# Counting edge pairs by a sort on the chip, and three tables of row sums, in an eight-block graph network

## The chip, the cores and the metric

The kernel runs on one core of a Trainium2 chip. The metric is device time in microseconds (us) of one launch. The engines are PE (TensorE: matmuls and transposes; PEld is its weight load), DVE (VectorE), ACT (ScalarE), POOL (GpSimd, which here issues the indirect DMAs) and SP (SyncE, which issues the plain DMAs). They run side by side and meet at semaphores. SBUF is the memory on the core, 128 partitions wide; PSUM holds PE's results; the tables lie in DRAM.

## What is computed

Four layers, each a graph block and a feed-forward block with a residual. There are N = 2500 nodes of D = 256 values, one list of 42,500 edges (list 1) for the graph blocks, and a second list of 131,072 edges (list 2) for the attention that gates the third layer's feed-forward block.

```python
def block_l0_gnn(x):                       # list 1
    msg = relu(x[src] + edge_attr @ We + be)
    agg = segment_sum(msg, dst, N)
    return relu(batchnorm((x + agg) @ W + b))
x = x + l0_gnn(layernorm(x));  x = x + experts(8, layernorm(x))          # soft gates
x = x + gcn(layernorm(x));     x = x + experts(6, layernorm(x), top=2)
x = x + gat(relu(gcn(layernorm(x))))                                     # list 1
x = x + experts(4, layernorm(x), top=2, scores=gat4(list 2))             # 4 heads, list 2
x = x + dot_attention8(layernorm(x)); x = x + experts(8, layernorm(x), top=2)
```

Wherever an aggregation runs over edges after layer 0, the kernel uses dense tables: entry (s, d) of `pairs1` (2500 x 2500, 25 MB in DRAM) is the number of times that the edge s to d occurs in list 1, `pairs2` the same for list 2. An edge of list 2 whose end lies beyond node 2499 is dropped.

## The kernel before

Every engine has a program written by hand; at the end of a stage SP, ACT, PE and DVE meet (`stage_end`), POOL does not. 2500 nodes lie as 20 tiles of 125 partitions. The stages in order are: setup; the edge stage (`edges_*`); the end of the first gnn (`gin_*`); the experts of layer 0 (`experts_*` with "l0e"); GCN and experts of layer 1; GCN, neighbour maxima ("l2m") and attention ("l2c") on list 1; the experts of layer 2 as far as they don't need their gate ("early"); neighbour maxima ("l2h", `nbmax_*`) and attention ("l2j") on list 2, called the fourth gnn's below; then layer 3.

**Edge stage.** List 1 is worked in 340 columns of 125 edges, four columns a group, 85 groups. For a column POOL gathers the source rows (L810), PE adds them to the edge's own product (L632), ACT takes the relu, DVE compares the column's destinations with each other (L725) so that PE can add up rows of the same node, ACT keeps the sums (L669), and POOL adds them to one of two tables in DRAM in turn by an indirect DMA with addition (L823). An addition waits until the one before it on the same table has landed. Beside this PE spreads the keys (source * 2500 + destination) over all partitions (L505, L515) and DVE compares each key with the others of its batch (L527 for list 1, L545 for list 2): this gives an element's count in the batch and its rank, and elements that are not the first of their key are sent to spare entries behind the table. List 2 is coded up to column 704 here, and the rest, 320 columns, between the products of the layer 0 experts, whose loop is written out for that.

**Pair counts.** A column of counts goes to DRAM by one indirect DMA of 4-byte elements, 340 for list 1 and 1024 for list 2, all at line L760. Since a key may come again in another batch these add to what is there; only the first batch of a table is written plainly, and a batch waits until the ones before it on its table have landed. 132 of list 1 are issued between POOL's edge instructions, from column 112 on; the other 1232 follow in `pairs_pool`, those of list 2 in turn on two `pairs2` tables. SP waits for them at L2573 (list 1, ahead of layer 1) and at L2589 (list 2, ahead of "l2h"). SP also writes zeros to the three tables during the edge stage, 25 stores each.

**Readers.** `gin_sp` loads both tables of sums, `gin_dve` adds them (L871). "l2h" loads a block of rows of both `pairs2` tables (at L188, as every plain load), PE transposes and adds them in PSUM, ACT keeps them, DVE takes maxima (L1706). "l2j" runs 100 steps of 125 x 500 pairs: DVE computes three heads' scores (L2032), POOL adds the fourth (L2020), ACT takes exponentials, PE adds the two tables' counts into PSUM by two matmuls with the identity (`count`, L1924), and DVE multiplies four heads' exponentials by the count (L2038) for PE's value product (L1934).

## Time and profile before

| what | us |
|---|---|
| median of three runs (lowest, highest) | 6114.23 (6103.04, 6123.57) |
| the run that was profiled | 6106.91 |
| its span | 6105.1 |
| busy in the span: PE, DVE | 4911.4, 3790.3 |
| busy in the span: POOL, ACT | 3154.4, 1630.8 |
| L760 on POOL, 1364 instructions | 2148.0 |
| DMA traffic | 523.44 MB |

In the rows below a line such as L760 is a line of the kernel before. A group names its line, engine, operation, result and operands, their shapes where asked for, and the count; behind the bar stand its busy time, the mean of one in ns, and the idle time of the engine just before them with what ended it ("issue" is time in which the engine waited for nothing that the profile shows). Times of a timeline are from the beginning of the span, and like instructions in a row are joined (x3).

### The profile page before, as it was taken

The page shows a single profiled execution, that of the slowest core. Times are in us where ns is not written, and L with a number is a line of the kernel's source. Part 1 is how long each engine was busy: PE and PEld are TensorE (multiplying, and loading weights), DVE is VectorE, ACT ScalarE, POOL GpSimd, SP SyncE. Part 2 cuts the span into 40 slices and gives each one's busy share as a digit, 9 for nine tenths or more (in the row PEclk, how much of TensorE's full clock was granted, in tenths as well). Part 3 has the DMA queues.
Part 4 walks back from the last instruction along what each step waited for, and adds up shares of the span by engine and source line. Part 5 has one row for each costly group of instructions (what it writes and reads, how often), then busy time and mean ns, then how long its engine had stood idle before and what let it go on. Part 6 is the DMA issues. An engine that isn't in the chain of part 4 may idle for free.

```text
span 6105.1 us, 70206 instructions
## 1 busy us (share of the span) xinstructions
PE 4911.4 (80%) x23433; PEld 2942.6 (48%) x23497; DVE 3790.3 (62%) x7229; ACT 1630.8 (27%) x2765; POOL 3154.4 (52%) x2151
## 2 busy tenths in 40 slices
PE   5766676666999888989569798577766999999999
PEld 3544444434555665567456555573223333222266
DVE  6797668876786311120325500599996998777744
ACT  2111111112222102210232221127772002666521
POOL 5778888887888788887878877102220000000000
PEclk8888777777999988999778799789998999999999
DMA  7767666665544795569899776984433011222200
GB/s 189 156 141 138 122 129 121 128 97 65 11 11 13 73 92 16 18 52 115 107 142 109 55 76 57 161 178 122 112 102 78 25 29 28 81 82 82 79 11 28
DMA packets 557251, 523.44 MB, mean 86 GB/s; under 512 B 262297, under 2 KB 488531, under 8 KB 555816
## 3 DMA queue, kind: packets, MB, share of 16 engines
q1 hardware_dynamic: 295560, 427.91, 32.0%
q0 software_dynamic: 260352, 90.13, 24.7%
q8 instruction: 164, 2.69, 0.2%
q14 instruction: 147, 1.20, 0.1%
q10 hardware_dynamic: 1028, 1.52, 0.1%
HBM read 365.58 MB, written 153.75 MB: 85 GB/s over the span
## 4 chain that ended last, share of the span: by engine, by line
POOL 33%; PE 23%; issue 16%; DVE 14%; DMA 9%; SPq 5%; ACT 1%; DVEq 0%; ACTq 0%; POOLq 0%
POOL pairs L760 29%; PE PS L2391 6%; PE PS L2228 5%; DVE MXS L2269 4%; DVE WORK L2032 4%; SPq L188 4%; DMA pairs<-PAIR_CNT,PAIR_IDX 3%; DVE XT L545 3%; DMA WORK<-x_table,WORK 3%; POOL sums L823 2%; PE PS L1058 2%; PE PS L1030 2%; DMA sums<-WORK,XT 2%; POOL WORK L810 2%; PE PS L2249 2%
## 5 line engine op out<-in xcount | busy, mean ns | idle before, releaser
L760 POOL DMA_INDIRECT pairs<-PAIR_CNT,PAIR_IDX x1364 | 2148.0, 1575 | 514.1 <-issue 471.7
L545 DVE SCALAR_TENSOR_TENSOR XT<-PS,ROWS 128x1024 f32<-128x1024 f32 (+1 forms) x704 | 694.0, 1048 | 164.7 <-PE PS L515 148.4
L823 POOL DMA_INDIRECT sums<-WORK,XT x340 | 532.1, 1565 | 172.2 <-issue 94.6
L2462 DVE SCALAR_TENSOR_TENSOR WORK<-WORK 125x1000 f32<-125x1000 f32 x400 | 462.1, 1197 | 152.8 <-ACT WORK L2430 152.1
L632 PE MATMUL PS<-WORK,IDENT 125*125 125x256 f32 x680 | 277.0, 497 | 272.3 <-DMA WORK<-x_table,WORK 271.6
L2228 PE MATMUL PS<-ROWS 32*125 32x500 f32 x3200 | 451.1, 633 | 28.9 <-DVE MXS L2269 19.2
L2269 DVE TENSOR_REDUCE MXS<-PS 125x4 f32<-125x2000 f32 x200 | 438.8, 2235 | 22.1 <-PE PS L2249 18.1
L2430 ACT ACTIVATE WORK<-PS 125x1000 f32<-125x1000 f32 x400 | 380.0, 1002 | 239.4 <-PE PS L2379 239.4
L675 ACT ACTIVATE WORK<-PS 125x256 f32<-125x256 f32 x340 | 131.0, 385 | 1157.4 <-PE PS L632 1157.4
L2020 POOL TENSOR_TENSOR WORK<-WORK,ROWS 125x500 f32<-125x500 f32 x100 | 126.0, 1260 | 603.3 <-ACT WORK L1984 603.3
L1706 DVE CUSTOM_DVE_ANT_0 ROWS<-ROWS 125x1250 f32<-125x1250 f32 x200 | 281.2, 1457 | 246.5 <-ACT ROWS L1692 246.4
L810 POOL DMA_INDIRECT WORK<-x_table,WORK x340 | 342.6, 1008 | 128.1 <-issue 88.7
L1672 PE MATMUL PS<-IDENT,WORK 125*125 125x125 f32 x1920 | 260.4, 305 | 179.9 <-DMA WORK<-pairs 90.8
L1058 PE MATMUL PS<-WORK 128*125 128x256 f32 x1760 | 398.6, 380 | 3.8 <-ACT WORK L1127 3.8
L1030 PE MATMUL PS<-XT,WORK 128*128 128x500 f32 x880 | 394.8, 592 | 6.1 <-ACT WORK L1127 2.6
L515 PE MATMUL PS<-ROWS 128*128 128x512 bf16 x704 | 245.6, 470 | 170.2 <-DVE XT L545 153.0
L1058 PEld LDWEIGHTS PS<-WORK 128*125 128x125 f32 x1760 | 330.5, 188 | 86.6 <-issue 35.4
L545 DVE SCALAR_TENSOR_TENSOR ROWS<-PS,ROWS 128x512 f32<-128x512 f32 (+1 forms) x320 | 297.5, 985 | 119.5 <-PE PS L515 119.5
L1449 PE MATMUL PS<-Y,WORK 125*125 x1600 | 355.5, 386 | 10.9 <-DMA WORK<-pairs 10.9
L1672 PEld LDWEIGHTS PS<-IDENT,WORK 125*125 125x125 f32 x1920 | 254.6, 220 | 185.9 <-DMA WORK<-pairs 93.8
L1449 PEld LDWEIGHTS PS<-Y,WORK 125*125 125x125 f32 x1600 | 306.2, 192 | 64.8 <-issue 17.4
L632 PEld LDWEIGHTS PS<-WORK,IDENT 125*125 125x125 f32 x680 | 150.0, 239 | 359.0 <-DMA WORK<-x_table,WORK 335.4
(338 smaller groups left out, 7932.0 us busy)
## 6 DMA issues: line engine op xcount, KB each, us to landing
WORK<-pairs SPq DMA_DIRECT2D x400, 218.8 KB
pairs<-ROWS SPq DMA_DIRECT2D x75, 976.6 KB, 7.2
WORK<-pairs SPq DMA_DIRECT2D x48, 1093.8 KB
WORK<-pairs SPq DMA_DIRECT2D x80, 546.9 KB
pairs<-PAIR_CNT,PAIR_IDX POOLq DMA_INDIRECT x1364
WORK<-pairs SPq DMA_DIRECT2D x40, 382.8 KB
XT<-pairs SPq DMA_DIRECT2D x12, 1093.8 KB
mask_t<-ROWS SPq DMA_DIRECT2D x40, 273.4 KB
```

The source lines that it names most:

```text
L545: dve.scalar_tensor_tensor(junk[:, slot:slot + width // SUPER, :].rearrange("p a n -> p (a n)"), PS[:, bank + (0 if both else h):bank + (2 ...
L632: pe.matmul(PS[0:P, 2 + k % 2, 0:D], IDENT[0:P, 0:P], GATH[0:P, k % 8, :], start=False, stop=True).then_inc(sem("edge_added"), 1)
L760: pool.indirect_dma_start(table, bass.IndirectOffsetOnAxis(idx[:, n:n + 1], 0), cnt[:, n:n + 1], None, compute_op=op).then_inc(sem(done), 16)
L810: pool.indirect_dma_start(GATH[:, k % 8, :], None, x_table, bass.IndirectOffsetOnAxis(SRCI[:, k:k + 1], 0)).then_inc(sem(f"gathered{k % 8} ...
L823: pool.indirect_dma_start(sums[c], bass.IndirectOffsetOnAxis(SROW[:, k:k + 1], 0), SUMMED[:, k % 8, :], None, compute_op=ALU.add).then_inc ...
L1030: ins = pe.matmul(PS[:, m, 0:CH], w1[:, k, m * 128:(m + 1) * 128], XT[:, k, c * CH:(c + 1) * CH], start=k == 0, stop=k == 1)
L1058: ins = pe.matmul(PS[0:P, 6 + j // 2, (j % 2) * D:(j % 2 + 1) * D], h, w3[:, k, :], start=k == 0, stop=k == kk - 1)
L1449: ins = pe.matmul(sums_of(j), TABLE_IN[u][0:P, j * P:(j + 1) * P], Y256[:, ds(i * TABLES + u, 1), :], start=False, stop=False, skip_group_ ...
L1672: ins = pe.matmul(PS[0:P, 3 * b + j // 4, j % 4 * P:(j % 4 + 1) * P], bufs[m % len(bufs)][c][0:P, j, b * P:(b + 1) * P], IDENT[0:P, 0:P], ...
L2228: ins = pe.matmul(PS[0:P, banks[g], 0:CH], HT[group(g), m, t * P:(t + 1) * P], HT[group(g), m, c * CH:(c + 1) * CH], start=True, stop=last)
L2269: dve.tensor_reduce(MXS[:, at:at + G4], PS[0:P, b:b + G4, 0:CH], AX, ALU.max).then_inc(sem("l3m_read"), 1)
L2462: dve.scalar_tensor_tensor(E3[q % 8], E3[q % 8], 1.0, A3[n % 4][0:P].unsqueeze(1).to_broadcast([P, 2, CH]), ALU.min, ALU.mult).then_inc(se ...
```

## The change

The keys of each list are sorted as a whole. List 1 lies as 128 x 512 keys, list 2 as 128 x 1024, filled up with a key that is larger than all. The sort is a bitonic network: a step within the partitions is a minimum and a maximum on DVE (`exchange`), and a level of steps across partitions is done on the transposed keys, which PE turns into PSUM and ACT copies back. Directions are kept by changing signs of keys. Each engine's part is a generator that is advanced four steps a group (DVE) or one step a column (PE, ACT, three steps ahead), both lists in turn; the two lists need about 196 and 209 of the 340 steps. From the sorted keys DVE marks where a key differs from the next, finds by a scan where its run began, and so has the count of each distinct key at the last element of its run. That element gets the key as its index, all the others an index of their own among 131,072 spare entries behind the table. So no entry is written twice, and `put_count` writes without addition and without waiting for an earlier one: 333 columns for list 1 and 1024 for list 2, all in `pairs_pool`, behind the edge stage. There is one `pairs2` table, and 50 stores of zeros instead of 75.

The sums of rows go to three tables in turn instead of two. The experts of layer 0 lose the key work and become a loop. "l2h" reads one table. "l2j" loads one table, six steps deep, has no `count` on PE, and DVE reads the count from SBUF.

```diff
--- before.py
+++ after.py
 RANK = 1024
+SPARE_KEYS = 128 * 1024
+NO_KEY = float(PAIRS + SPARE_KEYS)
 GR = 4
 SUPER = 4
+WIDTH = (512, 1024)
+USED1 = -(-E1 // WIDTH[0])
+SCATTERS1 = -(-E1 // 128)
...
-        sums = [dram(f"sums{c}", [N + 128, AGG]) for c in range(2)]
+        sums = [dram(f"sums{c}", [N + 128, AGG]) for c in range(3)]
...
+        def halves(v, j):
+            v = v.rearrange("p (h q j) -> p h q j", q=2, j=j)
+            return v[:, :, 0, :], v[:, :, 1, :]
+
+        def levels(l):
+
+            free = WIDTH[l].bit_length() - 1
+            for a in range(1, free + 8):
+                yield a, max(0, a - free), min(a, free)
+
+        def sort_dve(dve, l):
+
+            st, width = Steps(dve, f"sort{l}"), WIDTH[l]
+            keys, spare = EXCHANGED[l]
+            places, changes, starts, cross = PLACES[l], CHANGES[l], STARTS[l], CROSS[l]
+            prev, following, carried = (SIDE[:, l, q:q + 1] for q in range(3))
+            free, turns = width.bit_length() - 1, 0
+
+            def turned():
+                st.wait()
+                dve.sem_inc(sem(f"sort{l}_ready"), 1)
+
+            def exchange(j):
+                st.wait()
+                first, second = halves(keys, j)
+                low, high = halves(spare, j)
+                st.go(dve.tensor_tensor(low, first, second, ALU.min))
+                st.go(dve.tensor_tensor(high, first, second, ALU.max))
...
+                yield
+                if across:
+                    turned()
+                    yield
+                    yield
+                    keys, spare, turns = spare, keys, turns + 1
+                    dve.wait_ge(sem(f"sort{l}_kept"), turns)
+                    for b in reversed(range(across)):
+                        exchange(2 ** b)
+                        keys, spare = spare, keys
+                        yield
+                    turned()
+                    yield
+                    yield
+                    keys, spare, turns = spare, keys, turns + 1
+                    dve.wait_ge(sem(f"sort{l}_kept"), turns)
+                for b in reversed(range(within)):
+                    exchange(2 ** b)
+                    keys, spare = spare, keys
+                    yield
+
...
+            st.wait()
+            st.go(dve.tensor_tensor_scan(starts, spare, spare, 0.0, ALU.max, ALU.max))
...
+            if l == 1:
+                st.go(dve.scalar_tensor_tensor(PAIR_IDX[:], keys, PAIRS - 1.0, places, ALU.add, ALU.add))
...
+            def blocks(v):
+                pe.wait_ge(sem(f"sort{l}_ready"), turns + 1)
+                for b in range(width // 128):
+                    ins = pe.transpose(PS[:, SORT_BANKS[l] + b // 4, b % 4 * 128:(b % 4 + 1) * 128],
+                                       v[:, b * 128:(b + 1) * 128], IDENT[:])
+                ins.then_inc(sem(f"sort{l}_turned"), 1)
...
+        def sort_act(act, l):
...
+                        act.wait_ge(sem(f"sort{l}_turned"), turns)
+                        banks = slice(SORT_BANKS[l], SORT_BANKS[l] + width // 512)
+                        act.activation(spare.rearrange("p (b n) -> p b n", n=512), PS[:, banks, :], ACT.Copy
+                                       ).then_inc(sem(f"sort{l}_kept"), 1)
+                        yield
...
+        AHEAD = 3
+
+        def advance(sorts, count=1):
+            for q in range(count):
+                for s in sorts:
+                    next(s, None)
...
-            for c in range(2):
+            for c in range(3):
...
-                done = 3 * ZP - len(zeros)
-                due = -(-3 * ZP * g // (NG - 6))
+                done = 2 * ZP - len(zeros)
+                due = -(-2 * ZP * g // (NG - 6))
...
                     if j == 2 and g + 1 < NG:
                         dst_rows(g + 1)
-                    if g == 1 and j == 0:
-                        pe.wait_ge(sem("keys_ready"), 1)
-                    for p in pairs_of(g)[j // 2:j // 2 + 1]:
-                        key2_rows(pe, p, j % 2, 6 + j % 2)
-                    if j == 3:
-                        if g:
-                            pe.wait_ge(sem("keys1_coded"), GR * g)
-                        key1_rows(pe, g)
                     if k:
                         sum_of(k - 1)
                     pe.wait_ge(sem(f"gathered{k % 8}"), 16 * (k // 8 + 1))
                     pe.matmul(PS[0:P, 2 + k % 2, 0:D], IDENT[0:P, 0:P], GATH[0:P, k % 8, :],
                               start=False, stop=True).then_inc(sem("edge_added"), 1)
+                    advance(sorts, 1 if k else 1 + AHEAD)
...
                 if k >= 8:
-                    act.wait_ge(sem(f"rows_added{k % 2}"), 16 * ((k - 8) // 2 + 1))
+                    act.wait_ge(sem(f"rows_added{(k - 8) % 3}"), 16 * ((k - 8) // 3 + 1))
...
-                st.wait()
-                if g:
-                    finish(g - 1, True)
...
-                for p in pairs_of(g):
-                    for h in range(2):
-                        key2_codes(dve, p, h, JUNK_EARLY, 6)
-                    coded += 1
-                key1_codes(dve, g)
-            dve.wait_ge(sem("keys1_coded"), GR * NG)
-            dve.wait_ge(sem("keys_coded"), PAIR_OF * coded)
-            finish(NG - 1, False)
-            st.wait()
-            finish(NG - 1, True)
+                advance(sorts, GR)
...
+        def put_count(pool, table, done, idx, cnt):
+            pool.indirect_dma_start(table, bass.IndirectOffsetOnAxis(idx, 0), cnt, None,
+                                    compute_op=ALU.bypass).then_inc(sem(done), 16)
...
             def add(k):
-                c = k % 2
+                c = k % 3
...
-                if k >= 2:
-                    pool.wait_ge(sem(f"rows_added{c}"), 16 * (k // 2))
+                if k >= 3:
+                    pool.wait_ge(sem(f"rows_added{c}"), 16 * (k // 3))
...
             for k in range(K1):
                 add(k)
                 if k + 8 < K1:
                     gather(k + 8)
-                if k == FIRST1:
-                    pool.wait_ge(sem("zeroed1"), 16 * (ZP + 1))
-                for n in range(pairs, max(0, EARLY1 * (k + 1 - FIRST1) // (K1 - FIRST1))):
-                    add_pair1(pool, n)
-                    pairs += 1
-            assert pairs == EARLY1
...
-                for c in range(2):
+                for c in range(3):
...
-                dve.wait_ge(sem(f"gin_sums{c}"), 2 * LOADED)
-                st.step(dve.tensor_tensor(SUMS_T[0][:, four(c)], SUMS_T[0][:, four(c)], SUMS_T[1][:, four(c)], ALU.add))
+                dve.wait_ge(sem(f"gin_sums{c}"), 3 * LOADED)
+                for q in (1, 2):
+                    st.step(dve.tensor_tensor(SUMS_T[0][:, four(c)], SUMS_T[0][:, four(c)], SUMS_T[q][:, four(c)], ALU.add))
...
         def pairs_pool(pool):
 
-            pool.wait_ge(sem("zeroed2"), 16 * 2 * (ZP + 1))
...
+            pool.wait_ge(sem("zeroed1"), 16 * ZP)
+            pool.wait_ge(sem("pairs_coded"), 1)
+            for n in range(SCATTERS1):
+                put_count(pool, pairs1, "pairs_added", PAIR1_IDX[:, n % 4, n // 4:n // 4 + 1],
+                          PAIR1_CNT[:, n % 4, n // 4:n // 4 + 1])
+            pool.wait_ge(sem("zeroed2"), 16 * ZP)
+            pool.wait_ge(sem("pairs2_coded"), 1)
+            for n in range(K2):
+                put_count(pool, pairs2, "pairs2_added", PAIR_IDX[:, n:n + 1], PAIR_CNT[:, n:n + 1])
+            pool.wait_ge(sem("pairs_added"), 16 * SCATTERS1)
+            pool.wait_ge(sem("pairs2_added"), 16 * K2)
...
-            if s == "l0e":
-                for i in range(E // 2):
-                    pair_of_experts(i)
-            else:
-                with pe.Fori(0, E // 2) as i:
-                    pair_of_experts(i)
+            with pe.Fori(0, E // 2) as i:
+                pair_of_experts(i)
...
-        J_IN = [[flat(WORK, (2 * u + c) * CH, CH) for c in range(2)] for u in range(3)]
+        J_DEEP = 6
...
-            for table, to in zip(pairs2, J_IN[n % 3]):
-                spread(sp, f"l2j_at{n % 3}", to, rows_of(table)[t:t + 1, :, c * CH:(c + 1) * CH]
-                       .rearrange("t p n -> p (t n)"))
+            spread(sp, f"l2j_at{n % J_DEEP}", J_IN[n % J_DEEP], rows_of(pairs2)[t:t + 1, :, c * CH:(c + 1) * CH]
+                   .rearrange("t p n -> p (t n)"))
...
                     outs_ahead(sp)
-                sp.wait_ge(sem("l2j_counted"), n - 2)
+                sp.wait_ge(sem("l2j_prob"), n - J_DEEP + 1)
...
-            def count(n):
-                pe.wait_ge(sem(f"l2j_at{n % 3}"), 2 * LOADED * (n // 3 + 1))
...
-                    ins = pe.matmul(PS[0:P, COUNT_BANKS[n % 2], 0:CH], IDENT[0:P, 0:P], J_IN[n % 3][q][0:P],
-                                    start=q == 0, stop=q == 1)
...
             def prob(n):
                 dve.wait_ge(sem("l2j_exp"), 4 * n + 4)
-                dve.wait_ge(sem("l2j_counted"), n + 1)
+                dve.wait_ge(sem(f"l2j_at{n % J_DEEP}"), LOADED * (n // J_DEEP + 1))
                 dve.scalar_tensor_tensor(J_E[n % 3], J_E[n % 3], 1.0,
-                                         PS[0:P, COUNT_BANKS[n % 2], 0:CH].unsqueeze(1).to_broadcast([P, 4, CH]),
+                                         J_IN[n % J_DEEP][0:P].unsqueeze(1).to_broadcast([P, 4, CH]),
                                          ALU.min, ALU.mult).then_inc(sem("l2j_prob"), 1)
...
             idle(sp)
             early_sp(sp, ("L2_ffn_W1", "L2_ffn_W2"), "L2_ffn_b2")
-            for c in range(2):
-                sp.wait_ge(sem(f"pairs2_added{c}"), 16 * ADDED2[c])
-            nbmax_ahead(sp, "l2h", pairs2)
-            nbmax_sp(sp, "l2h", pairs2, False)
...
+            nbmax_sp(sp, "l2h", [pairs2], False)
+            for n in range(J_DEEP):
...
```

## Rows read from the trace of the kernel before

**Rows 1.** The page, part 4: the chain that ended last, by line.

```profile
POOL pairs L760 29%; PE PS L2391 6%; PE PS L2228 5%; DVE MXS L2269 4%; DVE WORK L2032 4%; SPq L188 4%; DMA pairs<-PAIR_CNT,PAIR_IDX 3%; DVE XT L545 3%; DMA WORK<-x_table,WORK 3%; POOL sums L823 2%; PE PS L1058 2%; PE PS L1030 2%; DMA sums<-WORK,XT 2%; POOL WORK L810 2%; PE PS L2249 2%
```

**Rows 2.** Groups of POOL, edge stage: count, busy, mean ns, idle and its releasers.

```profile
L823 POOL DMA_INDIRECT sums<-WORK,XT x340 | 532.1, 1565 | 172.2 <-issue 94.6 <-DMA sums<-WORK,XT 38.2 <-ACT WORK L669 29.6
L810 POOL DMA_INDIRECT WORK<-x_table,WORK x332 | 333.7, 1005 | 101.2 <-issue 86.9 <-PE PS L632 11.0 <-DMA sums<-WORK,XT 2.4
L760 POOL DMA_INDIRECT pairs<-PAIR_CNT,PAIR_IDX x132 | 203.8, 1544 | 40.6 <-issue 40.6
```

**Rows 3.** Timeline of SP: start, us, instruction.

```profile
1426.15 0.84 SPq L188 DMA_DIRECT2D Y<-sums  x2
...
2059.24 187.84 SPq L188 DMA_DIRECT2D WORK<-pairs  x80
...
3848.36 15.74 SPq L188 DMA_DIRECT2D WORK<-pairs  x8
```

**Rows 4.** Waits of SP's queue: us in all, how often, the longest.

```profile
SPq L2589 <- DMA pairs<-PAIR_CNT,PAIR_IDX: 42.3, 1, 42.3
```

**Rows 5.** Timeline of POOL in the edge stage; in brackets the idle time before.

```profile
63.36 1.58 POOL L823 DMA_INDIRECT sums<-WORK,XT  x1 [9.80 <-DMA sums<-ROWS]
...
66.53 1.58 POOL L823 DMA_INDIRECT sums<-WORK,XT  x1 [0.30 <-issue]
...
467.89 1.58 POOL L823 DMA_INDIRECT sums<-WORK,XT  x1 [0.30 <-issue]
```

**Rows 6.** Groups of DVE by form.

```profile
L401 DVE TENSOR_TENSOR ROWS<-ROWS 128x512 f32<-128x512 f32 x4 | 2.7, 676 | 0.1
...
L2479 DVE TENSOR_TENSOR X<-X,WORK 125x256 f32<-125x256 f32 x20 | 8.2, 414 | 0.0
...
L725 DVE SCALAR_TENSOR_TENSOR WORK<-PS,WORK 125x125 f32<-125x125 f32 x340 | 97.5, 341 | 3.6 <-PE PS L606 3.6
```

**Rows 7.** Stretch: us, PE, PEld, DVE, ACT, POOL busy, clock, DMA share, GB/s.

```profile
50.00:1426.00 1376.00, 910.84 (x2920) 596.53 (x2964) 1064.29 (x3247) 222.18 (x673) 1069.63 (x804) 0.77 0.68 129
```

**Rows 8.** Groups of POOL from 3200 to 3478 us.

```profile
L760 POOL DMA_INDIRECT pairs<-PAIR_CNT,PAIR_IDX x136 | 229.8, 1690 | 49.2 <-issue 48.9 <-DMA pairs<-PAIR_CNT,PAIR_IDX 0.3
```

**Rows 9.** Timeline from 3228 to 3233 us.

```profile
3229.37 1.13 DVE L1793 SCALAR_TENSOR_TENSOR WORK<-ROWS,GAT 125x875 f32<-125x875 f32 x1 [0.90 <-PE PS L1755]
3230.19 1.73 POOL L760 DMA_INDIRECT pairs<-PAIR_CNT,PAIR_IDX  x1 [0.30 <-issue]
```

**Rows 10.** Timeline of DVE, from 1452 us.

```profile
1452.96 1.23 DVE L871 TENSOR_TENSOR Y<-Y,ROWS 125x1028 f32<-125x1028 f32 x1
```

**Rows 11.** Line L1165, the experts' sums: layer 0, then layer 1.

```profile
L1165 DVE SCALAR_TENSOR_TENSOR X<-PS,G,X x160: 468/476/484, 1555.3 to 2022.2; 125x256 f32<-125x256 f32 x160
...
L1165 DVE SCALAR_TENSOR_TENSOR X<-PS,G,X x120: 473/482/486, 2353.5 to 2654.2; 125x256 f32<-125x256 f32 x120
```

**Rows 12.** Timeline of POOL behind the edge stage.

```profile
1435.95 0.99 POOL L760 DMA_INDIRECT pairs<-PAIR_CNT,PAIR_IDX  x1 [0.30 <-issue]
1437.24 0.98 POOL L760 DMA_INDIRECT pairs<-PAIR_CNT,PAIR_IDX  x1 [0.30 <-issue]
```

**Rows 13.** DMA queue from 1620 to 1750 us: packets, MB, share.

```profile
q0 software_dynamic: 10090, 0.04, 41.5%
```

**Rows 14.** Line L1706, the neighbour maxima of the fourth gnn.

```profile
L1706 DVE CUSTOM_DVE_ANT_0 ROWS<-ROWS x160: 1451/1455/1462, 3871.4 to 4109.7; 125x1250 f32<-125x1250 f32 x160
```

**Rows 15.** Timeline of the fourth gnn's attention, beginning and middle.

```profile
4133.95 3.02 DVE L2032 SCALAR_TENSOR_TENSOR WORK<-ROWS,GAT 125x500 f32<-125x500 f32 x3
4134.25 1.53 POOL L2020 TENSOR_TENSOR WORK<-WORK,ROWS 125x500 f32<-125x500 f32 x1 [1.39 <-ACT WORK L1984]
...
4299.35 2.22 DVE L2038 SCALAR_TENSOR_TENSOR WORK<-WORK,PS 125x2000 f32<-125x2000 f32 x1
...
4300.85 1.25 POOL L2020 TENSOR_TENSOR WORK<-WORK,ROWS 125x500 f32<-125x500 f32 x1 [3.26 <-ACT WORK L1984]
4301.50 2.44 DVE L2032 SCALAR_TENSOR_TENSOR WORK<-ROWS,GAT 125x500 f32<-125x500 f32 x3
```

More of the change, by code:

```diff
@@ L553, in edges_sp @@
             sp.dma_start(WE[ED:ED + 1], a["L0_gnn_be"].rearrange("(e d) -> e d", e=1)).then_inc(sem("we_loaded"), 16)
-            zeros = [(table, f"zeroed{1 if table is pairs1 else 2}", at)
-                     for table in (pairs1, *pairs2) for at in range(ZP)]
+            zeros = [(table, name, at) for table, name in ((pairs1, "zeroed1"), (pairs2, "zeroed2")) for at in range(ZP)]
             def group(g):
@@ L610, in edges_pe @@
             dst_rows(0)
+            sorts = [sort_pe(pe, l) for l in range(2)]
             for g in range(NG):
@@ L763, in add_pair1 @@
-        def add_pair1(pool, n):
-            if n % SUPER == 0:
-                pool.wait_ge(sem("pairs_coded"), n // SUPER + 1)
-                if n:
-                    pool.wait_ge(sem("pairs_added"), 16 * n)
-            add_pair(pool, pairs1, "pairs_added", PAIR1_IDX, PAIR1_CNT, n, ALU.bypass if n < SUPER else ALU.add)
-        def batch_of(p):
-            if p >= FIRST_PAIRS:
-                return NG + p - FIRST_PAIRS
-            return next(g for g in range(NG) if p in pairs_of(g))
@@ L778, in build @@
-        adds = []
-        for p in range(S2 // 2):
-            for parts in ([list(range(PAIR_OF * p, PAIR_OF * (p + 1)))] if joined(p) else
-                          [list(range(PAIR_OF * p + SUPER * h, PAIR_OF * p + SUPER * (h + 1))) for h in range(2)]):
-                adds.append(parts)
-        table_of = {n: u % 2 for u, parts in enumerate(adds) for n in parts}
-        before_of = {parts[0]: sum(len(other) for other in adds[u % 2:u:2]) for u, parts in enumerate(adds)}
-        ADDED2 = [sum(len(parts) for parts in adds[c::2]) for c in range(2)]
@@ L786, in build @@
-        assert sorted(table_of) == list(range(K2))
-        def add_pair2(pool, n):
-            c = table_of[n]
-            if n % PAIR_OF == 0:
-                pool.wait_ge(sem("pairs2_coded"), batch_of(n // PAIR_OF))
-            if before_of.get(n, 0):
-                pool.wait_ge(sem(f"pairs2_added{c}"), 16 * before_of[n])
-            first = n in adds[0] or n in adds[1]
-            add_pair(pool, pairs2[c], f"pairs2_added{c}", PAIR_IDX, PAIR_CNT, n, ALU.bypass if first else ALU.add)
+                advance(sorts, GR)
@@ L2701, in _ @@
             early_pe(pe)
[L2702 removed]
+            nbmax_pe(pe, "l2h", 1)
             idle(pe)
```

379 lines of the change are left out of this document (189 added, 190 removed).

## The prediction

> **What bounds the kernel now.** I first read the chain that ended last: its largest piece is one line, the indirect DMAs that POOL issues for the pair counts, 29% of the span [rows 1]. Such a share says only that POOL works without a break; where the others wait for it has to be looked up. In the edge stage they do: from the first sum to 1426 us POOL issues 340 adds of row sums (1.565 us each), 332 gathers (1.005) and 132 pair adds (1.544), each with about 0.3 us of issue before it, 1070 us of work and 222 us of such issue out of 1376 [rows 2]. The stage ends when the last row sum has landed and SP may load the sums (1426.15) [rows 3]. After that POOL is alone with its remaining 1232 pair adds while normalizations, experts and aggregations run, and only one wait on SP shows it again: 42.3 us ahead of the fourth gnn's neighbour maxima [rows 4]. So two places pay for the pair counts directly: the edge stage, in which POOL is the bound, and that wait. The span is 6105.1 us, the run that was profiled took 6106.9, and the median of the three timed runs is 6114.2, 7.3 above it; the sum is made against the profiled run and those 7 are added at the end.
>
> **Edge stage.** Removed from POOL: 132 pair adds, 132 x (1.54 + 0.30) = 243 us. What stays per edge column is an add and a gather, 1.565 + 1.005 + 0.60 = 3.17 us. The third table must be zeroed before the third add: the second add waited 9.8 us for its table and came at 63.36, the third at 66.53 [rows 5]; one more table of the same size puts the third at about 76. Then 337 columns x 3.17 = 1068 us and a landing of 4 give 1148 us as the floor, against 1426.
>
> Now what the sort adds. Its steps go four per group of four columns, on two lists in turn, so DVE is to do per group: four rank comparisons of 0.341, and eight exchanges, four on 512 columns per half and four on 256, each a minimum and a maximum. I have no such pair in the trace; the nearest rows are tensor_tensor on SBUF operands, 0.676 us for 512 columns and 0.414 for 256 [rows 6]. That is 1.4 + 0.4 for two small codes + 4 x (1.35 + 0.83) = 10.5 us per group, less than POOL's 12.7. By the loops of the change list 2 needs 209 steps and list 1 about 196, of 340, so both are done by column 210. What it replaces on DVE is larger: 1064 us of DVE stood in this stretch [rows 7]. PE had 911 us there, 2.7 per column with the key broadcasts that go away; the 168 transposes that come lie under that. On ACT there are 28 copies against 222 us of work in 1376. None of these three is over POOL's 3.17 per column, so their work costs nothing as long as POOL sets the pace; if it doesn't, see the second rival.
>
> Two costs remain. First, the exchanges read both operands from SBUF, and POOL then gets in later: in the stage where DVE ran such operations back to back, POOL's indirect DMAs averaged 1.690 us instead of 1.544 [rows 8], and one that was issued at 3230.19, inside a DVE operation of 1.13 us begun at 3229.37, took 1.73 [rows 9]. So the price is the rest of one DVE operation. Here the operations are shorter but denser: 2 instructions x 209 columns x 0.12 = 50 us; the ends are 0, if the short ones never collide, and 100, with 0.146 scaled up for the density. Second, the hand-overs DVE to PE to ACT to DVE, 28 of them, each of which can hold the order of PE; about 1 us each, less what three tables save where an add waited for the one before it (38.2 us in all [rows 2]): I take 25, between 0 and 100: from the third add at 66.53 to the 113th at 467.89, ahead of the first pair add, POOL took 401.4 us for 110 columns [rows 5], 3.65 each and 0.48 more than its own work, and 209 x 0.48 = 100. End of the stage: 1148 + 50 + 25 = 1223, that is 203 us earlier.
>
> **Third table behind the edges.** The last addition of the two tables began at 1452.96 [rows 10], 26.8 us after their loads were issued at 1426.15. A third table is half as much again, 13 us, of which the part that is latency and not transfer is not paid twice: I take +10, between 0 and 13.
>
> **Layer-0 experts.** The broadcasts and comparisons of list 2 leave the loop, which then is the same as that of layer 1. Its 40 chunks ran from 1555.3 to 2022.2, 11.7 us each; the 30 of layer 1 took from 2353.5 to 2654.2, 10.0 each [rows 11]. 40 x 10.02 = 401 instead of 467: -66 us. PE is the cover there; nothing else is late.
>
> **The puts.** There are 333 + 1024 = 1357 of them, no fewer than the 1364 before: writing once saves no DMA. What goes is the adding form, and the order between them. Two plain ones in a row stand in the trace, the first of a table: 0.99 and 0.98 us with 0.30 between, 1.29 us [rows 12]. All 1357 now lie behind the edges: 1223 + 1357 x 1.29 = 2974. List 1 is complete at 1653, ahead of its first reader, which began at 2059.24 [rows 3] and begins some 260 us earlier now; list 2 is wanted where SP now waits, at 3806, and then at 3806 - 203 + 10 - 66 = 3547. So 570 us of cover hide it, and the wait of 42.3 goes: -42. Whether 16 DMA engines keep up is unknown from two puts: adds at 1.85 us (1.54 + 0.30) kept them 41.5% busy [rows 13], 0.77 us for each, which fits under 1.29. If they don't, the cover lasts up to a pitch of 1.71.
>
> **Neighbour maxima of the fourth gnn.** One table instead of two to load and to transpose. DVE's 160 reductions of 1.455 us are 233 of the 240 us from first to last [rows 14], and the first comes 23 us after the first load was issued at 3848.36 [rows 3]. Half the loads: -15 us, between 0 and -30.
>
> **Attention of the fourth gnn.** The count came to DVE from PSUM, now it comes from SBUF. 400 matmuls of PE go, but DVE sets the pace. In its cycle the long product (2.22 us) starts at 4299.35, POOL's addition (1.25) falls in its second half, at 4300.85, and the three scores then take 2.44 [rows 15]. At the beginning, where POOL's addition fell wholly on scores, which read two SBUF operands, they took 3.02 [rows 15]. With the product reading two SBUF operands too, I expect POOL to get in at its end and to hold the scores up in full each time: 100 x (3.02 - 2.44) = +58 us. The ends are 0, if the product gives way, and +84, the whole 1.25 less the 0.41 already paid. The Trainium skill (SBUF — State Buffer, Who interferes with whom) says that a DVE instruction with two SBUF inputs contends with a GpSimd instruction that reads SBUF, and that the loser blocks for the whole instruction; by its full block the median would be 5883. The trace agrees as far as the 3.02 goes.
>
> **Sum.** -203 + 10 - 66 - 42 - 15 + 58 = -258 us; 6107 - 258 = 5849 for a run like the profiled one, and 5856 with the 7 of the median. The other times here are on that level too.
>
> **Rivals.** (a) *No port price in the attention*: the product runs on as before, 5856 - 58 = 5798. For it: the product's time hardly depends on what else runs in the trace. Against it: the 3.02. (b) *The sort sets the pace of the edges*: the hand-overs keep PE, ACT and DVE in step, and each of the 209 columns goes on at the 4.03 us of now instead of 3.17. That is 180 us less the 75 already counted, 5961. For it: in the first columns the pace was 3.65 with POOL's load already as it will be. Against it: the comparisons that held it up are gone. (c) *Puts are no cheaper than adds*, and this is the one that ends slower. At the 1.85 us of an undisturbed add the last put is out at 3733 and the maxima wait for it: 3740 instead of 3848 begins them, -108 - 15 + 58 = -65, 6049. At the 1.97 us that the adds really averaged behind the edges (1232 in 2422 us) it is 3896: +48 - 15 + 58, 6205, slower. The point from which it decides is a pitch of 1.90. For it: puts in a long row are not in the trace, and 4-byte writes may pile up in the DMA queues when tables are loaded beside them. Against it: the pair of 1.29, and the 0.77 us of DMA. The Trainium skill (DMA: Bandwidth & Descriptors, Specifications) states that transfers below 512 B are done as read-modify-write; by that a plain 4-byte put would load the DMA engines like an add, and no run here shows it yet.
>
> **How the numbers follow.** Forecast 0.50, (a) 0.15, (b) 0.20, (c) at 1.85 0.06, (c) at 1.97 and above 0.07, a loss of cover that leaves nothing either way 0.02. The likeliest case gives 5856. Its own range, from the ends of the port price, the hand-overs and the maxima, is 5790 to 5930. To hold 8 in 10 it must reach (a), with its hand-overs at nothing, and (b): 5765 to 5985. The chances: faster by over 0.3% (18 us, about what a measurement of this kernel can tell from no change) 0.91, within it 0.02, slower 0.07.
>
> **What the profile of the changed kernel would show.** The loads of the row sums begin at about 1223; after 1426 - 203 + 10 the chunks of layer 0 take 10.0 us each; POOL's puts take 0.98 us and end near 3000; no wait of SP for them ahead of the maxima; POOL's adds and gathers in the first 209 columns are longer by 0.12 on average than after; in the attention the scores take about 3.0 and POOL's addition starts behind the product's end. It is wrong if POOL shows idle time for ACT or for landings through the first 200 columns, if DVE is busy without a break there, or if puts show gaps far over 0.3 us.

## The result, and the profile after

The changed kernel takes 5717.4 us (median of four runs, 5710.41 to 5721.46) against 6116.43 before: ratio 0.9349, 95% interval 0.9329 to 0.9368, 399 us less. Forecast was 5856, 258 less, with 5765 as the lower end; so the direction was right and the time lies outside the range. The profiled run took 5721.46, its span is 5719.7.

The page of the kernel after: the dynamic DMA queue, the chain by engine (before, POOL had 33% of it) and the group of the puts.

```profile
q0 software_dynamic: 108704, 90.13, 10.6%
...
PE 57%; DVE 19%; DMA 8%; issue 7%; POOL 5%; SPq 3%; ACT 1%; DVEq 0%; ACTq 0%; POOLq 0%
...
L834 POOL DMA_INDIRECT pairs<-PAIR_CNT,PAIR_IDX x1357 | 1356.6, 1000 | 454.8 <-issue 454.8
```

SP's timeline after, the rows that answer to [rows 3]; no wait of SP for the counts is left [rows 4].

```profile
1188.18 0.84 SPq L194 DMA_DIRECT2D Y<-sums  x2
...
3426.55 331.21 SPq L194 DMA_DIRECT2D WORK<-pairs  x80
```

POOL's groups after, first while the sort runs (50 to 710 us), then without it (710 to 1177), against [rows 2].

```profile
L862 POOL DMA_INDIRECT sums<-WORK,XT x191 | 320.2, 1676 | 86.0 <-issue 53.7 <-DMA sums<-ROWS 17.9 <-ACT WORK L795 12.9
L849 POOL DMA_INDIRECT WORK<-x_table,WORK x191 | 203.1, 1063 | 58.2 <-issue 53.6 <-PE PS L757 2.4 <-DMA sums<-WORK,XT 2.1
...
L862 POOL DMA_INDIRECT sums<-WORK,XT x144 | 227.4, 1579 | 56.7 <-issue 38.7 <-ACT WORK L795 16.2 <-DMA sums<-WORK,XT 1.8
L849 POOL DMA_INDIRECT WORK<-x_table,WORK x142 | 140.6, 990 | 43.2 <-issue 38.1 <-PE PS L757 4.6 <-DMA sums<-WORK,XT 0.6
```

The experts' sums of layer 0 after, against [rows 11]: durations, first and last start.

```profile
L1188 DVE SCALAR_TENSOR_TENSOR X<-PS,G,X x160: 473/483/486, 1324.6 to 1730.5; 125x256 f32<-125x256 f32 x160
```

A timeline of the attention on list 2 after, against [rows 15].

```profile
3856.59 2.23 DVE L2039 SCALAR_TENSOR_TENSOR WORK<-WORK 125x2000 f32<-125x2000 f32 x1
...
3858.10 1.83 POOL L2021 TENSOR_TENSOR WORK<-WORK,ROWS 125x500 f32<-125x500 f32 x1 [3.26 <-ACT WORK L1985]
3858.75 3.02 DVE L2033 SCALAR_TENSOR_TENSOR WORK<-ROWS,GAT 125x500 f32<-125x500 f32 x3
```

To see where time came from I took the times at which SP clears a stage's semaphores; the differences are the lengths of the stages (us), here and for the experiments below. "Maxima 1" are the neighbour maxima of list 1, "maxima 2" those of list 2 with SP's wait ahead of them.

| stage | before | after | all adds | larger tables | separate spares | lane spares | packed | far apart | PSUM + pause |
|---|---|---|---|---|---|---|---|---|---|
| edges | 1387.2 | 1142.8 | 1139.6 | 1389.7 | 1397.7 | 1395.0 | 1135.3 | 1134.3 | 1146.3 |
| gin | 56.8 | 71.0 | 73.1 | 55.7 | 57.2 | 57.3 | 70.4 | 71.6 | 69.1 |
| experts, layer 0 | 508.0 | 445.2 | 445.3 | 509.4 | 509.4 | 509.4 | 442.2 | 445.2 | 445.3 |
| GCN, layer 1 | 213.6 | 209.6 | 266.9 | 226.3 | 216.9 | 209.5 | 252.7 | 268.3 | 209.8 |
| GCN, layer 2 | 221.1 | 214.8 | 215.3 | 244.5 | 220.4 | 215.4 | 268.3 | 214.5 | 214.4 |
| first loads | 22.7 | 15.5 | 15.7 | 29.2 | 28.6 | 17.3 | 34.8 | 15.5 | 15.9 |
| maxima 1 | 205.8 | 149.5 | 133.5 | 236.1 | 203.0 | 128.0 | 270.5 | 136.3 | 133.8 |
| attention 1 | 273.2 | 268.3 | 269.4 | 295.3 | 272.7 | 269.8 | 268.3 | 269.0 | 269.5 |
| early experts | 293.4 | 284.9 | 286.0 | 295.5 | 296.3 | 285.9 | 284.8 | 286.8 | 285.0 |
| maxima 2 | 305.6 | 240.2 | 588.8 | 288.6 | 301.5 | 315.0 | 240.1 | 568.8 | 240.5 |
| attention 2 | 466.2 | 524.3 | 524.4 | 466.4 | 468.0 | 467.7 | 524.3 | 524.0 | 466.7 |

The largest thing that the forecast lacked is in the maxima of list 1: 56.3 us, and 7.2 in their first loads, in a part that the change doesn't touch. The windows by stretch show that stage before, then after (fields as in [rows 7]).

```profile
2981.00:3188.00 207.00, 122.47 (x800) 119.33 (x800) 62.80 (x107) 58.51 (x81) 162.36 (x98) 0.80 1.09 166
```

```profile
2670.00:2820.00 150.00, 105.04 (x800) 102.47 (x800) 61.52 (x100) 57.32 (x80) 116.22 (x103) 0.90 0.98 229
```

The 16 DMA engines have work nearly all the time in both (shares of 1.09 and 0.98; a share over 1 counts packets that overlap), but move 166 GB/s before and 229 after. POOL is at work in both.

### The profile page after: what moved, and what is told of

Same layout as the page of the kernel before. It is cut to its first block, busy times and chain, and to the rows that moved or that the text cites. A ratio compares the mean times of both kernels' runs of the same rounds, so it can differ in the third digit from the quotient of the medians.

```text
span 5719.7 us, 63806 instructions
## 1 busy us (share of the span) xinstructions
PE 4553.8 (80%) x21444; PEld 2700.3 (47%) x21444; DVE 2937.4 (51%) x4757; ACT 1652.0 (29%) x2790; POOL 2451.6 (43%) x2144
## 4 chain that ended last, share of the span: by engine, by line
PE 57%; DVE 19%; DMA 8%; issue 7%; POOL 5%; SPq 3%; ACT 1%; DVEq 0%; ACTq 0%; POOLq 0%
PE PS L1091 7%; PE PS L1063 6%; PE PS L2392 6%; PE PS L1462 6%; PE PS L2229 6%; DVE WORK L2033 5%; DMA WORK<-x_table,WORK 5%; PE PS L1074 4%; DVE MXS L2270 4%; DVE WORK L2039 4%; DVE ROWS L1719 3%; PE PS L1768 3%; POOL sums L862 3%; PE PS L1268 2%; PE PS L1257 2%
## 5 line engine op out<-in xcount | busy, mean ns | idle before, releaser
L834 POOL DMA_INDIRECT pairs<-PAIR_CNT,PAIR_IDX x1357 | 1356.6, 1000 | 454.8 <-issue 454.8
L862 POOL DMA_INDIRECT sums<-WORK,XT x340 | 555.3, 1633 | 144.3 <-issue 93.9
L2021 POOL TENSOR_TENSOR WORK<-WORK,ROWS 125x500 f32<-125x500 f32 x100 | 182.5, 1825 | 1006.1 <-ACT WORK L1985 1006.1
L1188 DVE SCALAR_TENSOR_TENSOR X<-PS,G,X 125x256 f32<-125x256 f32 x280 | 122.8, 480 | 618.2 <-PE PS L1091 618.0
L822 DVE SCALAR_TENSOR_TENSOR WORK<-PS,WORK 125x125 f32<-125x125 f32 x340 | 98.0, 345 | 642.0 <-PE PS L738 642.0
L1938 PE MATMUL PS<-WORK,Y 125*32 125x500 f32 x800 | 175.7, 968 | 273.0 <-DVE WORK L2039 273.0
L1685 PE MATMUL PS<-IDENT,WORK 125*125 125x125 f32 x1600 | 239.8, 321 | 130.3 <-ACT ROWS L1705 107.3
L1462 PEld LDWEIGHTS PS<-Y,WORK 125*125 125x125 f32 x1600 | 305.6, 191 | 54.0 <-issue 7.1
L2004 ACT ACTIVATE WORK<-WORK,GAT 125x500 f32<-125x500 f32 x400 | 270.6, 708 | 167.4 <-DVE WORK L2033 167.4
```

What stands on the lines that cost most here:

```text
L834: pool.indirect_dma_start(table, bass.IndirectOffsetOnAxis(idx, 0), cnt, None, compute_op=ALU.bypass).then_inc(sem(done), 16)
L862: pool.indirect_dma_start(sums[c], bass.IndirectOffsetOnAxis(SROW[:, k:k + 1], 0), SUMMED[:, k % 8, :], None, compute_op=ALU.add).then_inc ...
L1462: ins = pe.matmul(sums_of(j), TABLE_IN[u][0:P, j * P:(j + 1) * P], Y256[:, ds(i * TABLES + u, 1), :], start=False, stop=False, skip_group_ ...
```

## The experiments

**Adds or puts?** My first thought: POOL's adds took DMA time from the loads, its plain puts don't. First only the puts that fall into that stage, then all of them, were made additions.

```diff
-                                    compute_op=ALU.bypass).then_inc(sem(done), 16)
+                                    compute_op=op).then_inc(sem(done), 16)
...
+                          ALU.add if 748 <= n < 888 else ALU.bypass)
```

> The changed kernel, with 140 of the 1357 puts (columns 748 to 887 of list 2, the ones that POOL issues from about 2630 us on, while the third gnn's neighbour maxima load their table) in the adding form; the values are the same. Theory: that stage became 56 us shorter (205.8 to 149.5 us between its barriers) because plain puts leave the 16 DMA engines to the loads, and adds did not. Then the stage goes back to 195 to 210 us, the adds take 1.5 to 1.75 us each, the dynamic queue's share in that stretch goes from 2.4% to about 20%, the puts end near 3090 instead of 2996 and so still ahead of their reader, and the whole is some 55 us longer, about 5775. Rival: the stage is shorter for another reason (its table was completed earlier, or less is stored beside it); then it stays at 150 and the whole at 5717.

Measured: the stage took 134.4 us, shorter than with plain puts, most adds at 1.55 us; the whole 5703.7 (one run). The theory fell.

> The changed kernel with all 1357 puts in the adding form, still without any order between them; the values are the same. It separates writing plainly from the rest of the change. By the theory of the DMA engines each add costs 1.85 to 1.97 us of POOL with its issue, the last one is out between 3697 and 3860, SP waits for it ahead of the fourth gnn's neighbour maxima, which now begin at 3437, and the whole is 260 to 420 us longer: 5980 to 6140. The maxima of list 1 take 195 to 210 us again, and each of the two GCN aggregations and the attention on list 1 is 4 to 7 us longer. Rival: it was the order between the adds that made them slow and held the queues; then without it adds are out by 3100 and the whole stays within 20 us of 5717.

Measured: 6109.6 us. The last add is out late and SP waits 348.9 us for it, where the theory had a wait as well; it also waits 56.9 us for the last add of list 1, ahead of the first GCN aggregation. But the maxima of list 1 took 133.5 us, and less that wait the other list-1 stages in the table are as after (the first aggregation 266.9 - 56.9 = 210.0). So writing plainly is worth the pace of POOL (1.577 us an add, 1.000 a put), on which the whole gain hangs, and not the stage in question. The additions themselves had changed, though. The dynamic queue in the experts of layer 1, before (150 adds in 284 us), then with all adds (133 in 250 us):

```profile
q0 software_dynamic: 21617, 0.09, 49.1%
```

```profile
q0 software_dynamic: 19015, 0.08, 22.6%
```

A packet took 0.491 x 284 x 16 / 21617 = 103 ns before and 47.5 ns here, for the same kind of add. One difference is where they go. Destinations of list 2 are drawn from 8192 numbers and 2500 count, so some 69% of its elements are dropped, and these go to spare entries: before, 1024 of them in 4 KB, a column's 128 side by side in 512 bytes; after, an own one for each element, 4 KB from lane to lane.

**Where the spares lie.** Three variants of the kernel before: only the tables made longer; then a column of list 2 with its own 128 spares, side by side; then the same spares 4 KB from lane to lane, as the change lays them. The edit of the last, cut:

```diff
-        pairs2 = [dram(f"pairs2_{c}", [PAIRS + 128 * PAIR_OF, 1]) for c in range(2)]
+        pairs2 = [dram(f"pairs2_{c}", [PAIRS + 128 * K2 + 8, 1]) for c in range(2)]
...
-                                     spares_by_pair(SUPER * (s1 - s0)), ALU.min, ALU.add
+                                     by_pair(SPREAD[:, at]), ALU.min, ALU.add
...
+                    st.go(dve.tensor_scalar(SPREAD[:, 0:1], SPARE[:, 0:1], float(K2), float(PAIRS - N * K2), ALU.mult, ALU.add))
+                    for h in range(10):
+                        st.wait()
+                        st.go(dve.tensor_scalar(SPREAD[:, 2 ** h:2 * 2 ** h], SPREAD[:, 0:2 ** h], 2.0 ** h, None, ALU.add))
```

> The kernel before, with its three count tables made as long as those of the changed kernel (131,080 spare entries behind each instead of 1024, which nothing writes). It moves the tables in memory and changes nothing else. Where the tables lie is the rival for the 56 us that the maxima of list 1 lost: by it their stage goes from 206 to about 135 to 150 us. By the new theory (the elements of list 2 that are dropped, over two thirds of it, were all added to the same 1024 spare entries, and such additions hold the DMA engines about twice as long) it stays at 206.

> The run before it, and each column of list 2 has spare entries of its own, 128 for each of the 1024 columns, in place of 8 sets of 128 in turn. Adding, order, the two tables and the comparisons stay. New theory: a packet of the dynamic queue takes 45 to 50 ns in the experts of layer 1 instead of 103 (49.1% of 16 engines for 284 us over 21617 packets), the maxima of list 1 take 135 to 150 us instead of 206, and the two aggregations, the attention on list 1 and the early experts are 4 to 8 us shorter each. The whole is bounded by the last add, at 1.94 us a column 2390 us behind the edges instead of 2422: about 6080. Rival (tables' places): as the run before it.

> The kernel before, with longer tables and a spare entry of its own for each element of list 2, laid as the changed kernel lays them: 4 KB from lane to lane, where the run of separate columns had the 128 of a column side by side in 512 bytes. Adding, order, two tables and comparisons stay as before. Theory now: what slows the DMA engines is that most elements of a column, the dropped ones, go to one narrow place of memory; a place of 512 bytes a column is as narrow for one DMA as it was before. Then a packet of the dynamic queue takes about 47 ns in the experts of layer 1 (103 before, 107 with separate columns), and the maxima of list 1 take 134 to 150 us instead of 206. Rival: unsorted keys (each add goes to 40 places far apart, which sorted columns don't) cost the same; then it stays at 195 to 236 us and about 105 ns.

Measured: 6196.5, 6129.2 and 6021.7 us, beside 6108 for the kernel before (one run each). Longer tables alone made the maxima slower (236.1), so where the tables lie has a part, but the other way. Separate spares side by side brought it back to 203.0, not to the 150 that I expected. Spares 4 KB apart brought 128.0, and the other stages on list 1 to within 2 us of their times after; in the maxima the DMA engines moved 266 GB/s beside the adds, against 166 before. The queue in the experts of layer 1: longer tables (240 us), separate spares (240 us), lane spares (280 us).

```profile
q0 software_dynamic: 17287, 0.07, 70.4%
```

```profile
q0 software_dynamic: 17863, 0.07, 49.9%
```

```profile
q0 software_dynamic: 21833, 0.09, 23.0%
```

That is 156, 107 and 47.2 ns a packet, against 103 before; keys are unsorted, adding, and on two tables as before. Among tables of the same length, a place for each column instead of eight in turn took a third off, and laying a column's spares apart more than half of what was left. So successive DMAs into the same 4 KB count, and still more the many 4-byte writes of one DMA into one narrow place. How narrow is bounded from one side: both kernels set a source beyond node 2499 to 2499, so some 21% of list 2, up to 27 elements a column, lie in one row of 10 KB. The lane spares leave these adds there, and their packets are as short as with all adds (47.5 ns), where each entry of that row is written once.

**The mirror image.** The changed kernel with the spares of list 2 side by side (a column's 128 in 512 bytes), and all adds with successive columns far apart, for the rival that sorted keys make writes cheap.

```diff
+                other = ROWS[:, 2, 300:1324]
+                st.go(dve.tensor_scalar(other[:, 0:1], SPARE[:, 0:1], 1.0 - N, None, ALU.add))
...
+                    st.go(dve.tensor_scalar(other[:, 2 ** h:2 * 2 ** h], other[:, 0:2 ** h], 128.0 * 2 ** h, None, ALU.add))
...
-                st.go(dve.scalar_tensor_tensor(PAIR_IDX[:], keys, PAIRS - 1.0, places, ALU.add, ALU.add))
+                st.go(dve.scalar_tensor_tensor(PAIR_IDX[:], keys, PAIRS - 1.0, other, ALU.add, ALU.add))
```

> The changed kernel with the spare entries of list 2 laid the other way: the 128 of a column side by side in 512 bytes instead of 4 KB apart. Plain puts, sorted keys, one table as changed. Theory (narrow places): the maxima of list 1 go from 149.5 us to 180 to 205, the second GCN aggregation and the attention on list 1 are 4 to 8 us longer, the whole 5750 to 5780. Rival (sorting): the stage stays at 146 to 152 us and the whole at 5717, since keys are sorted and written plainly all the same.

```diff
-            for n in range(K2):
+            for n in (389 * q % K2 for q in range(K2)):
```

> All puts adding, as in the run of all adds, and the columns of list 2 in another order: every 389th, so that what one put writes lies far from what the last one wrote, as with unsorted keys. Rival (sorting keeps successive writes in near places): the maxima of list 1 go from 133.5 us to about 200, a packet of the dynamic queue in the experts of layer 1 from 47.5 ns to about 100. Theory (narrow places): 130 to 150 us and 45 to 55 ns, the whole near 6110 as before.

Measured: packed spares cost 232 us, 5949.3 in all, far more than I expected: both GCN aggregations lose 43 and 54 us, the maxima of list 1 121. The attention on list 1 lost nothing, as the last put began at 3035.6 us, ahead of it. The columns far apart changed nothing (136.3 us, 23.1% for the queue), and the lane spares had unsorted keys, so sorting has no part in it. The windows of the second GCN aggregation and of the maxima with packed spares, against 214 us at 119 GB/s and 150 us at 229 GB/s after:

```profile
2427.00:2696.00 269.00, 212.39 (x841) 164.47 (x842) 18.42 (x44) 0.00 (x0) 188.23 (x194) 0.89 0.79 94
2777.00:3048.00 271.00, 128.43 (x800) 125.84 (x800) 61.91 (x101) 58.00 (x81) 183.83 (x166) 0.72 0.97 126
```

POOL's instructions show nothing of it (0.96 us each, as after); it is the loads beside them that slow down. The run without exchanges (below) shows the same unasked: there each put of list 1 wrote 128 spares side by side, and gin, which loads the sums meanwhile, took 120.9 us instead of 71.0.

**The attention on list 2.** First the count through PSUM again; then the same matmul, but DVE still reads SBUF.

```diff
+                pe.matmul(PS[0:P, n % 2, 0:CH], IDENT[0:P, 0:P], J_IN[n % J_DEEP][0:P], start=True, stop=True
+                          ).then_inc(sem("l2j_counted"), 1)
...
-                                         J_IN[n % J_DEEP][0:P].unsqueeze(1).to_broadcast([P, 4, CH]),
+                                         PS[0:P, n % 2, 0:CH].unsqueeze(1).to_broadcast([P, 4, CH]),
```

> The changed kernel, with the count of the fourth gnn's attention again copied to PSUM by PE (one matmul with the identity a step instead of two, since there is one table) and read from there by DVE. Theory: the attention grew from 466 to 524 us because the long product's second SBUF operand keeps POOL's addition out until the product ends, so that it falls on the scores (3.02 us for three instead of 2.44). Then the scores are back at 2.44, the stage at about 466, and the whole at 5717 - 58 = 5659. Rival: it grew because the PE clock fell in that stage (0.99 to 0.57 granted) and PE's value product is late; this run brings that work back as well, so it would give the same, and the next run tells them apart.

> As the run before it, PE copies the count to PSUM in each step and DVE waits for that, but DVE reads the count from SBUF as the changed kernel does; PSUM's copy is not read. Theory (the product's second SBUF operand): the stage stays at 520 to 526 us and the scores at 3.02, while the granted clock of the stage is back near 0.9. Rival (PE's clock or its missing work): the stage falls to about 466.

Measured: 5657.5 us with the count in PSUM (four runs, ratio 0.9243, interval 0.9224 to 0.9261), the stage 466.6; with PE's work back but unread, 5709.6 and 525.0. DVE's groups of that stage, unread first, then from PSUM:

```profile
L2043 DVE SCALAR_TENSOR_TENSOR WORK<-ROWS,GAT 125x500 f32<-125x500 f32 x300 | 301.0, 1055 | 13.6 <-ACT ROWS L1607 13.6
L2049 DVE SCALAR_TENSOR_TENSOR WORK<-WORK 125x2000 f32<-125x2000 f32 x100 | 223.7, 2237 | 0.0
```

```profile
L2043 DVE SCALAR_TENSOR_TENSOR WORK<-ROWS,GAT 125x500 f32<-125x500 f32 x294 | 239.7, 866 | 13.3 <-ACT ROWS L1607 13.3
L2049 DVE SCALAR_TENSOR_TENSOR WORK<-WORK,PS 125x2000 f32<-125x2000 f32 x97 | 215.7, 2224 | 0.0
```

The product takes the same in both; POOL's addition (1.83 us unread, 1.26 from PSUM) and the scores pay. The granted clock of the unread run was 0.73, not the 0.9 that I wrote, against 0.57 after; the stage didn't answer to it.

**The edge stage.** Two tables of sums instead of three, and the sort without its exchanges, whose keys are then set to 0.

```diff
-                c = k % 3
+                c = k % 2
...
```

> The changed kernel with two tables of row sums instead of three; all else stays, the sort too. First theory: the second table's landings held POOL up in the kernel before, 3.60 us a column up to column 112 with the same work as now at 3.32. Then 340 columns lose about 0.28 us each, 95 us, less 13 us since the third add need not wait for a third table of zeros: edge stage 1143 + 82 = 1225, the end of the first gnn 71 - 14 = 57, the whole about 5785. Second theory: it was the key comparisons that held the columns up, and the third table saves nothing: edge stage 1130 to 1143, the end of the first gnn 57, the whole 5690 to 5705.

```diff
-                st.go(dve.tensor_tensor(low, first, second, ALU.min))
-                st.go(dve.tensor_tensor(high, first, second, ALU.max))
...
-            st.go(dve.tensor_tensor(keys, spare, changes[:, 1:width + 1], ALU.mult))
+            st.go(dve.tensor_scalar(keys, spare, 0.0, None, ALU.mult))
```

> The changed kernel without the minimum and maximum instructions of the sort; transposes, copies, sign changes and the 1357 puts stay, but every put goes to a spare entry, so the tables are zero. Only the edge stage is read. Theory: the exchanges cost POOL their share of the SBUF port and nothing else: in the first 190 columns adds go from 1.676 to 1.58 us and gathers from 1.063 to 0.99, 33 us in all, and the edge stage from 1143 to about 1110, at 3.20 us a column throughout. Rival: the hand-overs from DVE to PE to ACT cost as well; then the stage falls under 1095.

Measured: with two tables 5805.6 us, the edge stage 1230.4 and gin 64.2, near the first theory (5785, 1225 and 57). From the third add to the 210th POOL took 3.66 us a column; with three tables it took 3.33, and 3.20 from there on, where the sort is over. POOL's waits for a landing in the kernel before, up to 470 us (for ACT's copies it waited 22.7 us there), then in the whole run with two tables, which three reduce to 3.3 us:

```profile
POOL sums L823 <- DMA sums<-WORK,XT: 37.3, 15, 3.7
```

```profile
POOL sums L862 <- DMA sums<-WORK,XT: 124.7, 51, 3.8
```

Without exchanges the edge stage took 1119.2, 23.6 less than with them (I expected 33). POOL's groups in its first 640 us:

```profile
L860 POOL DMA_INDIRECT sums<-WORK,XT x193 | 308.3, 1597 | 89.7 <-issue 59.0 <-DMA sums<-ROWS 18.9 <-ACT WORK L793 8.9
L847 POOL DMA_INDIRECT WORK<-x_table,WORK x192 | 191.3, 996 | 58.4 <-issue 52.7 <-PE PS L755 3.7 <-DMA sums<-WORK,XT 1.8
```

An add is 79 ns and a gather 67 ns shorter than in the first window after, 28 us over 191 columns, and the stage lost 23.6. The transposes and copies are in both runs, so this says nothing of the hand-overs. POOL's rows after do: it waited 12.9 us for ACT's copies in the 660 us with the sort, and 16.2 in the 467 without.

**A better version.** Count from PSUM, and POOL holds back its last puts while the maxima of list 1 load.

```diff
+                if n == 738:
+                    pool.wait_ge(sem("rows_in_maxima"), 1)
...
+            sp.sem_inc(sem("rows_in_maxima"), 1)
```

> The count from PSUM (5657 us), and POOL holds back the last 286 puts until the maxima of list 1 are through; they then end near 3210 us, ahead of the 3437 at which they are wanted. If plain puts still cost that stage something, as the 134 us beside adds, which come at a slower pace, suggest, it goes from 147 to 115 to 135 us and the whole to about 5635. If they cost nothing, both stay: 147 and 5657.

Measured: 5649.2 us (four runs, 5644.39 to 5657.35), ratio 0.9254 to the kernel before (0.9235 to 0.9273). The maxima go from 146.2 with the count in PSUM alone to 133.8, now at 257 GB/s, so plain puts in separate places cost that stage some 12 us (one profile each). For the whole, where I expected 5635, no gain is shown: 8 us between medians is less than the spread of the runs, and measured against the kernel before beside it, the ratio is no lower (0.9254 against 0.9243). Against the changed kernel both versions are clearly faster.

## Why the prediction was wrong

By its own steps, with the profiled spans (6105.1 and 5719.7, so -385.4 where the sum had -258). The likeliest case's range, 5790 to 5930, is narrower than its three ends added up (5766 to 5996); the time lies below both.

- **Puts, and the stages behind the edges: the step that failed.** It said that "what goes is the adding form, and the order between them". A third thing went: the narrow place to which most elements of list 2 were written. The loads beside POOL were slowed by it, and the stages on list 1 and the early experts got 87 us shorter (63.5 in the maxima and their first loads, 23.7 in the two aggregations, the attention and the early experts), none of which stands in the sum. I had the row for it: 41.5% of 16 engines for 4-byte adds [rows 13]. I asked of it only whether puts would keep up, not what these queues cost the loads that run beside them, and I didn't ask where dropped elements go, though the diff says it. The lane spares show the cause: 86 us come off the kernel before (6108.0 to 6021.7) without any sort. The packed spares put 232 back on the changed kernel.
- **Edge stage: -203 forecast; the loads of the sums came 238 us earlier.** The pair adds, the floor of 1148 and the third table's zeros were right (third add at 80.0 us, 76 expected). The hand-overs, 25, cost nothing that shows in POOL's waits. The price of the port, 50, was 24. POOL's own pace was 3.20 us, not 3.17, 10 us. 1148 + 4 + 24 + 10 = 1186, and it was 1188. The mistake is the reading of [rows 5]. The add at 467.89 is the 114th, so 111 columns took 401.4 us, 3.62 each and 0.45 over POOL's work. That excess was charged to the engines' hand-overs; the larger part of it was the wait for a landing on one of two tables (37.3 us, against 22.7 for ACT's copies), which the third table removes. With two tables the stage takes 88 us more. Rival (b) fell with it: the columns beside the sort took 3.33 us, not 4.03.
- **Gin: +10**; in the table it is +14.2, and from the loads' issue to the end of the stage 50.6 us became 59.3. **Experts of layer 0: -66**, measured -62.8, 10.1 us a chunk.
- **Wait and maxima of list 2: -42 and -15**, measured -65.4 together: the wait is gone, and the stage without it went from 263.3 to 240.2, -23, inside the bounds of 0 to -30.
- **Attention of list 2: +58**, measured +58.1, by the mechanism: scores 3.02, POOL's addition over the product's end (it began 1.51 us into a product of 2.23 and ended 1.11 us behind it, among the scores), and back with the count in PSUM. Rival (a) fell with it. The Trainium skill (SBUF — State Buffer, Who interferes with whom) calls the port pair that the two engines share an exclusive lock; the trace agrees as far as POOL's addition, issued inside the product, came through only behind it. By the prediction's full block it would have been +84 (a median of 5882, not 5883); the measured price is the smaller.
- **Rival (c), puts no cheaper than adds, slower:** it did not come. Puts took 1.33 us with their issue. With all adds they went out at 1.94 us each ((2139.7 + 491.5) / 1357, busy and issue), between the rival's 1.85 and 1.97, and the whole took 6110: the rival was priced about right, and its condition didn't hold. The Trainium skill (DMA: Bandwidth & Descriptors, Specifications) says that transfers under 512 B are done as read-modify-write; the trace doesn't show a plain put loading the engines like an add, and the measurement decides: 194 puts in 250 us took 1.9% of the 16 engines, 133 adds 22.6%.

## What to carry to other kernels

Where many small writes run beside loads, look where the unwanted ones go: dropped elements sent to one narrow spare place can cost the loads more than the writes themselves; giving each its own place, kilobytes from lane to lane, took half a megabyte a table here. For a stage that is bound by DMA, price every queue that runs beside it, also those of engines that are off the critical path. And before a loss is charged to an engine, look in the list of waits at what ended the waits in that stretch; here a landing ended the larger part, and a third table removed it.

## What the hardware did that I had not expected

A put of 128 elements shows as 32 packets of the dynamic queue (6208 for 194), an add as 143 (19015 for 133), and a plain packet took 12 ns (0.019 x 250 x 16 / 6208) where an adding one took 47.5. Adds into a narrow place took 103 ns a packet. And plain puts into a narrow place, whose instructions took no longer, brought the loads beside them from 229 to 126 GB/s. Which part of the memory is shared there no run shows. Nor does one show why longer tables alone cost the kernel before some 88 us (one run); the spares and the tables lie elsewhere then, and that is all that can be said.
